# Regrouping GpSimd's column look-ups and telling readiness ahead of the next gather

## The diff under test

The column look-ups of a round are issued two, two, one and none in its four chunks, where they were one, one, one and two. The waits for the earlier look-ups to land, which stood ahead of every look-up but the first, are gone. The wait for the nearest gather's landing and the raising of `R.ready` stand ahead of the next gather instead of behind it.

```diff
-                    for m in ((0,), (1,), (2,), (3, 4))[k]:
-                        if m > 0:
-                            pool.wait_ge(R.col_got, 32 * PER * i + 32 * m)
-                            pool.sem_inc(turn_taken, 1)
+                    for m in ((0, 1), (2, 3), (4,), ())[k]:
                         look_up(m)
 
+                    pool.wait_ge(R.got[near], 16 * i + (16 if k < 2 else 32))
+                    pool.sem_inc(R.ready, 1)
                     pool.wait_ge(R.addr, c + RING)
                     pool.sem_inc(turn_taken, 1)
                     pool.wait_ge(R.copied, c)
                     pool.sem_inc(turn_taken, 1)
                     gather(ahead)
-
-                    pool.wait_ge(R.got[near], 16 * i + (16 if k < 2 else 32))
-                    pool.sem_inc(R.ready, 1)
                     if k == RING - 1:
                         pool.wait_ge(R.col_got, 32 * PER * i + 32 * PER)
```

## What the kernel has to compute

```python
x = x + L1_gnn_ref(relu(layernorm(x)), edge_index, edge_type, W_rel, ...)

seg  = edge_type * n + dst                       # n = 1250, 34 relations
agg  = segment_sum(x[src], seg, 34 * n)
mean = agg.reshape(34, n, -1) / maximum(cnt, 1.0)
h1   = einsum('rni,rio->no', mean, W_rel) + x @ W_root + b_rgcn
```

## Where the time went without the edit

| what | before |
|---|---|
| median of 3 runs | 2661.17 us (2634.45 to 2679.9) |
| the profiled execution's own time | 2645.74 us |
| its span | 2643.9 us |
| TensorE busy | 2322.8 us (88%) |
| VectorE busy | 1515.1 us (57%) |
| ScalarE busy | 1071.7 us (41%) |
| GpSimd busy | 975.4 us (37%), 1138 instructions |
| look-ups, line 687, two groups of 171 | 178.2 and 180.6 us busy, 1042 and 1056 ns each |
| row gathers, line 676, 139 of them | 144.8 us busy, 1042 ns each, 4.3 us (median) from issue to landing |
| message gathers of the sum stage, line 781, 184 of them | 218.3 us busy, 1186 ns each |

### One profiled run, no edit

The page is one execution under the profiler, slowest core; times in us unless marked ns, Lnnn a source line. Parts: engine busy times, 40 slices in busy tenths (PEclk is TensorE's granted clock), DMA queues, the critical chain, the costliest instruction groups (busy, mean ns, idle before and its releaser), DMA issues.

```text
span 2643.9 us, 50502 instructions
## 1 busy us (share of the span) xinstructions
PE 2322.8 (88%) x13014; PEld 2171.7 (82%) x13015; DVE 1515.1 (57%) x2625; ACT 1071.7 (41%) x1833; POOL 975.4 (37%) x1138
## 2 busy tenths in 40 slices
PE   3777889879999999999999967788798989977899
PEld 1455789879999999999999955567797979967899
DVE  6655578654443444444444447787456876877534
ACT  4212422334443444444444435555232455456321
POOL 4676200025655655556556557777000000000000
PEclk9999999989999999999999988999899989988899
DMA  6000105355566565665565567777212010021103
GB/s 222 8 0 0 48 26 205 144 173 195 186 202 191 190 203 196 193 205 198 194 200 190 185 206 230 235 230 238 87 42 89 0 42 0 13 72 48 48 12 106
DMA packets 121823, 347.21 MB, mean 131 GB/s; under 512 B 30391, under 2 KB 31371, under 8 KB 121717
## 3 DMA queue, kind: packets, MB, share of 16 engines
q1 hardware_dynamic: 79973, 219.37, 23.5%
q0 software_dynamic: 41808, 127.32, 16.5%
HBM read 258.18 MB, written 92.26 MB: 133 GB/s over the span
## 4 chain that ended last, share of the span: by engine, by line
PE 52%; DMA 15%; DVE 12%; issue 10%; ACT 4%; POOL 3%; DVEq 2%; SPq 1%; POOLq 1%; ACTq 0%
PE ps L1557 31%; PE ps L1625 13%; PE ps L1691 4%; DMA stage<-inv_table,stage 4%; DMA messages<-land 4%; DMA land<-messages,stage 3%; PE ps L1548 3%; DMA land<-in_L_gnn_W_rel 2%; POOL land L781 1%; DVE xw L1515 1%; DVE h_act L1136 1%; DMA h_act<-h_table,stage 1%; ACT land L873 1%; ACT xw L1015 1%; DVE land L1197 1%
## 5 line engine op out<-in xcount | busy, mean ns | idle before, releaser
L1557 PE MATMUL ps<-w_a,h_t 128*128 128x384 f32 x4968 | 913.0, 340 | 9.2 <-issue 4.3
L1557 PEld LDWEIGHTS ps<-w_a,h_t 128*128 128x128 f32 x4968 | 864.2, 189 | 19.7 <-issue 11.4
L1625 PE MATMUL ps<-xw,agg_w 128*128 128x384 f32 x2800 | 528.5, 351 | 65.8 <-DVE agg_w L1211 31.6
L1625 PEld LDWEIGHTS ps<-xw,agg_w 128*128 128x128 f32 x2800 | 515.1, 197 | 75.9 <-issue 65.8
L1464 DVE TENSOR_TENSOR h_t<-ps,h_t 128x256 fp32r<-128x256 f32 x408 | 172.6, 423 | 512.5 <-ACT h_t L979 512.5
L1557 PE MATMUL ps<-xw,h_t 128*128 128x384 f32 x2448 | 451.9, 341 | 0.0
L1557 PEld LDWEIGHTS ps<-xw,h_t 128*128 128x128 f32 x2448 | 428.9, 188 | 0.3 <-issue 0.3
L979 ACT ACTIVATE h_t<-ps 128x256 fp32r<-128x256 f32 x408 | 156.9, 385 | 529.5 <-PE ps L1557 410.4
L687 POOL DMA_INDIRECT stage<-slot_table,stage x171 | 178.2, 1042 | 245.8 <-DMA stage<-inv_table,stage 210.9
L781 POOL DMA_INDIRECT land<-messages,stage x184 | 218.3, 1186 | 63.0 <-issue 35.5
L1765 PE MATMUL ps<-xw,agg_w 128*128 x736 | 184.6, 388 | 63.8 <-DVE xw L1515 60.9
(11 more groups left out here) (223 smaller groups left out, 2122.9 us busy)
## 6 DMA issues: line engine op xcount, KB each, us to landing
land<-in_L_gnn_W_rel SPq DMA_DIRECT2D x198, 384.0 KB
messages<-land SPq DMA_DIRECT2D x136, 384.0 KB
land<-x_state SPq DMA_DIRECT2D x40, 384.0 KB, 3.1
messages<-land SPq DMA_DIRECT2D x9, 1536.0 KB, 17.0
land<-in_L_gnn_W SPq DMA_DIRECT2D x10, 1152.0 KB
x_state<-land SPq DMA_DIRECT2D x30, 384.0 KB, 2.3
adj<-x_state SPq DMA_DIRECT2D x10, 384.0 KB, 3.1
h_act<-x_state SPq DMA_DIRECT2D x1, 3840.0 KB, 13.3
```

Source lines behind the costliest of these rows:

```text
L1557: ins = pe.matmul(acc(h), h_t[:, a, k, :], w[:, b, k, h * HF:(h + 1) * HF], start=(k == 0 and a == 0 and b == 0), stop=(stop and k == KB - ...
L1625: ins = pe.matmul(ps[:, 2 + 2 * u + h, 0:wide], agg_w[:, a, b, :], xw[:, c, b, h * HF:h * HF + wide], start=first, stop=last, skip_group_c ...
```

## Measured

Change in run time: +1.3%.

| what | before | after |
|---|---|---|
| median | 2662.64 us (2634.45 to 2679.9, 10 runs) | 2691.1 us (2667.16 to 2696.72, 10 runs) |
| ratio after to before, 95% interval | | 1.0126 (1.0082 to 1.017) |
| profiled execution: own time, span | 2645.74, 2643.9 us | 2671.12, 2669.1 us |
| relation stage, first to last copy | 571.6 to 1530.1, 958.5 us | 572.8 to 1565.8, 993.0 us |
| last copy to the first sums | 1530.12 to 1553.74, 23.6 us | 1565.78 to 1581.84, 16.1 us |

The change makes the kernel slower, by about 1.3%. Between the two profiled executions the difference is 25.2 us: the relation stage lost 34.5 us, the way from its last copy to the first sums gained 7.6 us, the rest of the kernel gained 2.9 us, and the stage began 1.2 us later. A run more than 1.5% above the fastest of its kernel counts as slow, and ratios are formed from the other runs alone.

What follows compares the result with a forecast made beforehand. The prediction took TensorE to set the relation stage's pace, with GpSimd only just keeping up. 2661 us less 10 us at the sum stage's start, less 1 to 2 us of small waits, gave 2649 us, between 2626 and 2670.

Steps and rivals of the forecast that it cites:

- TensorE sets the pace and GpSimd only just keeps up: Relation stage before: TensorE busy 150.00 us in the 150 us from 1150, a round of four chunks 28.2 us, GpSimd without lead.
- GpSimd's 243 us of landing waits: Relation stage before: GpSimd waits 209.0 us before look-ups and 33.9 us before keeping answers, about 7.2 us of each round.
- The change gives GpSimd a lead, until it waits for the copies: Relation stage: with most landing waits gone, GpSimd gets chunks ahead until the copies hold it; about 3 us per round given back.
- The round of about 24 us: Relation stage: the time in which GpSimd could turn a round of four chunks after the change.
- In the middle this buys almost nothing, 1 to 2 us, since TensorE is full there: Middle of the relation stage: GpSimd's faster rounds gain almost nothing; 1 to 2 us of small waits taken off.
- At the end of the stage 10 us are gained: End of relation stage: with GpSimd ahead, the sum stage starts 10 us earlier, out of 13.5 us, carried through to the end.
- The way to the slower side: Relation stage: two look-ups' four transfers delay a gather, costing TensorE 1.2 us per round of 34, some 41 us; slower, chance 0.03.

## Afterwards

### Why the prediction was wrong

The prediction was 2649 us, within 2626 to 2670, a small gain. Measured were 2691.1 us against 2662.64 us, ratio 1.0126 (1.0082 to 1.017). The change of under 2% was foreseen as likeliest; its direction and the range were not.

**The main cause.** In the relation stage three chains run side by side at nearly the same pace: TensorE's products, GpSimd's look-ups and gathers, and SyncE's stores and weight loads, issued in order and nearly each waited for before the next. In each of the 34 relations SyncE issues one store right behind six weight loads, the last two still in flight. The change made GpSimd faster, and its gathers then fell on this store: gather packets began beside it in all 34 relations, against 10 before, and it took 4.68 us against 3.71 us. SyncE waited 391.9 us for its 136 stores, against 354.3 us before, ScalarE waited 37.5 instead of 13.1 us for a free buffer, TensorE waited for what came late, and the stage grew from 958.5 to 993.0 us. In the chain of waits that ended last, TensorE's products fell from 47.8% to 6.3%, and SyncE's stores and weight loads rose to 69.4%. That the loss passes through SyncE's order is shown by a run in which only that order was edited, one store ahead of two loads, with the changed GpSimd code and all transfers left alone: stage 955.5 us, kernel 2636.36 us, ratio 0.9928 (0.9893 to 0.9963). Its stores still had gathers beside them, and SyncE waited even longer for them (454.0 us), but only 107.1 us for the loads, as a store ran beside them. Holding one gather of each round until the store behind the loads had landed brought the time back as well: stage 955.8 us, ratio 0.9916 (0.9889 to 0.9943).

This agrees with the Trainium skill: its page "DMA: Bandwidth & Descriptors", section "Issuing engines are not separate DMA queues", says that DMAs started by different engines run on the same 16 DMA engines and interleave. Here the stores with no loads in flight ahead of them took 2.35 us on average, and the one behind the loads 3.71 us in the kernel before and 4.68 us after, where a gather always fell on it.

**Step by step.**

- *TensorE sets the pace and GpSimd only just keeps up.* Right for the kernel before (TensorE was busy 147.88 to 150.00 us in each 150 us from 700 to 1450 us), and the reading of GpSimd's 243 us of landing waits was right too. What it left out is SyncE. The 13.1 us for which ScalarE waited for it, and waits of 354.3 and 219.1 us for stores and loads in the kernel before, were there to be read, and the prediction never asked for them.
- *The change gives GpSimd a lead, until it waits for the copies.* Right: 234.0 us of waiting for copies, and VectorE never waited for it. The round of about 24 us that was forecast for it shows in no trace, as the copies held it.
- *In the middle this buys almost nothing, 1 to 2 us, since TensorE is full there.* This is the step that failed. A full TensorE bounds what can be gained, not what can be lost, and the loss was put at nothing without a look at SyncE's chain. The stage cost 34.5 us.
- *At the end of the stage 10 us are gained.* Right in kind: 7.6 us from the last copy to the first sums, and TensorE's wait before the turn went from 5.26 to 0.21 us. The size was somewhat less than said, as VectorE's first copy of the sum stage then waited 5.79 us for the bias row, which SyncE loads only behind the last store. With the loss in the middle taken away, by SyncE's reorder, the kernel came out at 0.9928 of before.
- *The way to the slower side: four look-up transfers ahead of a gather delay its landing, and readiness hands that to TensorE, near 2700 us.* The time was close (2691.1 us), but the mechanism was another, so that this was luck. The look-ups' bursts and the place of readiness are unchanged in the kernel with the reordered stores, and it lost nothing. Readiness moved alone, with the look-up waits kept, did cost 1.011 (1.0073 to 1.0148), with VectorE waiting 49.6 us for GpSimd, but in the changed kernel that wait is zero.

**What the parts do.** Taking out the look-up waits alone gave a ratio of 1.0159 (1.0104 to 1.0214), with 417.9 us of waits for stores. So the waits did unintended work: in one relation of the trace before, at 1270 us, the one between the last two look-ups of a round held the next gather back, and left a hole of 10.8 us in which the store could land.

**What stays open.** Why the profiled execution of the kernel before stayed in this favourable order over 34 rounds. The kernel's times reach from 2634.45 to 2679.9 us, and with SyncE's reorder in it three of four runs were long (2685.64 to 2696.03 us against 2643.88 us); in the one of these that was traced, VectorE waited 47.8 us for GpSimd. No trace of a longer run of the unedited kernel was seen. It is also open how much of the stores' extra time is due to the gathers alone: with the third gather of a round held instead of the second, gather packets began beside the store behind the loads in 33 of 34 relations, it took 4.03 us, and the kernel still came out at 0.9959 (0.992 to 0.9998). A hold on the second gather until the look-ups had landed was meant to keep gathers off that store without SyncE's count; it did so in 2 of 34 relations only, and three of its four runs were long (2695.94 to 2712.4 us against 2650.84 us). Moving the stores to ScalarE (ratio 1.0152) cost ScalarE 48.5 us of its own and so measured something else.

### What to carry to other kernels

Where one engine is full, list every other chain that comes near its pace, in-order DMA queues among them, before calling a change off the path. For an in-order queue, add up its waits for landings and what slack is left: here SyncE waited 573.4 us for stores and loads before and 607.1 us after, and the stage grew by 34.5 us. A wait that seems useless may keep two transfers apart. If taking it out costs time, look for the transfer that now collides, and give slack to the chain that carries it: with one store moved ahead of two loads the same change turned from 1.3% slower into 0.7% faster.

### What the runs showed of the hardware

- A 384 KB store took 2.35 us on average from the end of its issue to its landing when no weight loads were in flight ahead of it (kernel before): 2.01 us in the 45 cases with no gather packet beside it and 2.62 us in the 57 with some. Behind two loads of 384 KB it took 3.64 us in the 24 cases without gather packets, and 4.68 us in the kernel after, with gather packets beside it in all 34.
- GpSimd's readiness could be told before the gather that stands ahead of it in the program had started: in the kernel before, readiness was raised at 1529.88 us and VectorE's copy followed at 1530.12 us, and the gather that stands in front of the raising is shown at 1531.38 us. So GpSimd's queue ran ahead of its engine there, by some 1.5 us.
- One program ran at two paces. With the hold on the second gather until the look-ups had landed it ran 2650.84 us once and 2695.94 to 2712.4 us three times.
